# One transpose for the expert weights of four token tiles, and a shorter wait ahead of the transpose of the maxima

**Trace summary.** One profiled execution on the slowest core, in us unless ns is written; L12 is line 12 of the kernel. 1 busy time (PEld: TensorE's weight loads), 2 busy tenths in 40 slices (PEclk: granted clock), 3 DMA queues, 4 the chain that ended last, 5 costly groups with the idle time before them and its releaser, 6 DMA issues.

```text
span 392.0 us, 5819 instructions
## 1 busy us (share of the span) xinstructions
PE 356.9 (91%) x1800; PEld 284.9 (73%) x1800; DVE 259.6 (66%) x595; ACT 256.9 (66%) x651; POOL 217.9 (56%) x247
## 2 busy tenths in 40 slices
PE   2887886999999999999999999999999999999992
PEld 2566763768877878768867868767878877887881
DVE  4678566655676794855676894946637884584761
ACT  4764754756698956656699856656697756555651
POOL 4865862512678665312679665411678475666662
PEclk9998998999999999999999999999999999999998
DMA  6910001940210006530220006530220008551000
GB/s 201 263 56 1 1 0 45 254 135 23 69 72 0 2 28 204 131 99 15 78 71 3 27 28 168 154 102 12 80 81 0 28 28 225 177 180 39 28 0 27
DMA packets 27182, 30.74 MB, mean 78 GB/s; under 512 B 3048, under 2 KB 15824, under 8 KB 27152
## 3 DMA queue, kind: packets, MB, share of 16 engines
q1 hardware_dynamic: 26576, 30.24, 26.7%
q10 hardware_dynamic: 576, 0.13, 0.2%
HBM read 28.14 MB, written 2.23 MB: 77 GB/s over the span
## 4 chain that ended last, share of the span: by engine, by line
PE 65%; ACT 13%; DVE 11%; issue 5%; POOL 4%; POOLq 0%; DVEq 0%; ACTq 0%
PE SC L621 8%; PE UB L299 5%; PE GB L299 5%; PE UB L300 5%; PE UB L301 5%; PE GB L301 5%; PE GB L300 5%; PE DB L697 5%; PE DB L700 5%; PE DB L698 4%; ACT OT L851 3%; ACT E L910 3%; PE SC L588 2%; ACT Y L875 2%; PE SC L639 2%
## 5 line engine op out<-in xcount | busy, mean ns | idle before, releaser
L470 POOL TENSOR_TENSOR H_l<-work,H_h 128x512 fp32r<-128x512 f32 (+1 forms) x112 | 144.5, 1292 | 132.2 <-ACT H_h L935 114.3
L935 ACT ACTIVATE H_h<-work 128x512 fp32r<-128x512 f32 (+1 forms) x112 | 70.3, 628 | 19.9 <-DVE work L1282 16.1
L1269 DVE TENSOR_TENSOR work<-UB,WS 128x512 f32<-128x512 f32 x88 | 60.4, 687 | 32.1 <-PE UB L301 30.3
L941 ACT ACTIVATE GB<-GB 128x512 f32<-128x512 f32 x88 | 51.4, 588 | 30.1 <-PE GB L301 29.5
L1282 DVE TENSOR_TENSOR work<-work,GB 128x512 f32<-128x512 f32 x88 | 60.4, 687 | 7.1 <-issue 4.3
L299 PE MATMUL GB<-Y_h,Wg_h 128*128 128x512 f32 (+1 forms) x112 | 47.9, 428 | 0.9 <-DVE wT L1260 0.9
L299 PE MATMUL UB<-Y_h,Wu_h 128*128 128x512 f32 (+1 forms) x112 | 45.1, 403 | 2.5 <-DVE work L1284 1.7
L697 PE MATMUL DB<-H_h,Wd_h 128*128 128x512 f32 (+1 forms) x112 | 45.1, 403 | 0.5 <-ACT OF L949 0.5
L301 PE MATMUL GB<-Y_h,Wg_l 128*128 128x512 f32 (+1 forms) x112 | 44.8, 400 | 0.0
L700 PE MATMUL DB<-H_l,Wd_h 128*128 128x512 f32 (+1 forms) x112 | 44.2, 395 | 0.4 <-POOL H_l L470 0.4
L300 PE MATMUL GB<-Y_l,Wg_h 128*128 128x512 f32 (+1 forms) x112 | 44.5, 397 | 0.0
(11 more groups left out here) (224 smaller groups left out, 666.9 us busy)
## 6 DMA issues: line engine op xcount, KB each, us to landing
WS<-wT_rows SPq DMA_DIRECT2D x32, 256.0 KB, 4.0
WS<-wT_rows SPq DMA_DIRECT2D x16, 224.0 KB, 4.1
WS<-wT_rows SPq DMA_DIRECT2D x16, 192.0 KB, 3.7
WS<-wT_rows SPq DMA_DIRECT2D x16, 160.0 KB, 3.9
WS<-wT_rows SPq DMA_DIRECT2D x16, 128.0 KB, 4.1
out<-X SPq DMA_DIRECT2D x8, 256.0 KB, 2.3
X<-in_L_attn_x SPq DMA_DIRECT2D x3, 512.0 KB, 5.3
WS<-wT_rows SPq DMA_DIRECT2D x16, 96.0 KB, 3.4
```

The costliest lines, as they stand in the source:

```text
L470: nc.gpsimd.tensor_tensor(H_l[0:r, q, :], H[0:r, q, :], H_h[0:r, q, :].bitcast(F32), ALU.subtract).then_inc(lo_ready, 1)
L935: nc.scalar.activation(H_h[0:r, k % RING, :], H[0:r, k % RING, :], ACT.Copy).then_inc(hi_ready, 1)
L941: nc.scalar.activation(GB[s % 3][:, :], GB[s % 3][:, :], ACT.Silu).then_inc(s_ready, 1)
L1269: v.tensor_tensor(TU[:, s % 2, :], UB[s % 2][:, :], WS[:, w, :], ALU.mult).then_inc(u_used, 1)
```

**Timings so far.**

| what | before |
|---|---|
| time, median of 3 (range) | 395.92 us (394.83 to 396.49) |
| profiled execution: its own time, its span | 393.82 us, 392.0 us |
| busy PE / DVE / ACT / POOL | 91% / 66% / 66% / 56% |
| chain that ended last: PE, ACT, DVE | 65%, 13%, 11% |
| granted TensorE clock, mean | 0.987 of full speed |
| transposes of the expert weights (L652) | 32, median 0.272 us each |
| copies of the turned weights on DVE (L1260), 8x512 | 8, 0.67 us each |
| reduction of 128x128 out of PSUM on DVE (L1157) | 0.29 us |
| transposes of the maxima (L599) | 4, 0.27 us each; PE waited 2.0 us for them in all, 1.4 at the most |

**Computes.**

```python
# attention on layernorm(x), then x = x + layernorm(attention)
scores = jnp.where(causal, jnp.einsum('btd,bsd->bts', q, k) / scale, NEG_INF)
m = jnp.max(scores, axis=(-2, -1), keepdims=True)      # one maximum per sequence
e = jnp.exp(scores - m)
w = e / jnp.sum(e, axis=(-2, -1), keepdims=True)
a = jnp.einsum('bts,bsd->btd', w, v)
# experts on layernorm(x), then x = x + layernorm(y + shared)
topw, topi = jax.lax.top_k(jax.nn.softmax(xf @ gate_w.T), 2)
wdense[t, topi[t]] = topw[t] / topw[t].sum()           # T x 8
eo = jnp.einsum('eti,eih->eth', silu(xf @ wg[e]) * (xf @ wu[e]), wd[e])
y = jnp.einsum('te,eth->th', wdense, eo)
shared = silu(xf @ swg) * (xf @ swu) @ swd
```

**Modification.** The normalised weights `wn` are laid out with the four tiles of a half next to one another for each expert, so that one transpose of 32 columns replaces four of 8 columns. The turned weights then stand on 32 partitions of 128 columns in place of 8 partitions of 512, and the copy and the store to DRAM take this shape; the DRAM rows are as before. Apart from that, the transpose of the maxima waits for exponentials up to the last unit that uses its own PSUM bank (11 of 12 units with two banks, 7 of 12 with six), rather than for all of them.

```diff
-        wn = sb("wn", [P, NT, NE])
-        wT = sb("wT", [NE, T])
+        wn = sb("wn", [P, NH, NE, TPH])
+        wT = sb("wT", [NE * TPH, NH, P])
...
-                sp.dma_start(wT_rows[f, g], wT[:, g * HALF:(g + 1) * HALF]).then_inc(wT_stored, 16)
+                sp.dma_start(wT_rows[f, g].rearrange("e (t p) -> (e t) p", p=P), wT[:, g, :]).then_inc(wT_stored, 16)
...
             def max_row(b):
-                pe.wait_ge(exps_done, NU * (b + 1))
+                n = max(u for u in range(NU) if u % score_banks(b) == 0) + 1
+                pe.wait_ge(exps_done, NU * b + n)
                 pe.wait_ge(mx_ready, b + 1)
...
-                for t in range(TPH):
-                    last = nc.tensor.transpose(gate_bank(b, h)[0:NE, t * P:(t + 1) * P], wn[:, h * TPH + t, :], ident[:, :])
-                last.then_inc(wT_ps, 1)
+                nc.tensor.transpose(gate_bank(b, h)[0:NE * TPH, 0:P], wn[:, h, :, :].rearrange("p e t -> p (e t)"), ident[:, :]
+                                    ).then_inc(wT_ps, 1)
...
-                v.tensor_tensor(wn[:, :, :], wsel[:, :, :], grec[:, :, None].to_broadcast(full), ALU.mult
-                                ).then_inc(wn_ready, 1)
+                halves = "p (h t) e -> p h t e"
+                v.tensor_tensor(wn[:, :, :, :].rearrange("p h e t -> p h t e"), wsel[:, :, :].rearrange(halves, h=NH),
+                                grec[:, :, None].to_broadcast(full).rearrange(halves, h=NH), ALU.mult).then_inc(wn_ready, 1)
...
-                v.tensor_copy(wT[:, h * HALF:(h + 1) * HALF], gate_bank(b, h)[0:NE, :]).then_inc(wT_ready, 1)
+                v.tensor_copy(wT[:, h, :], gate_bank(b, h)[0:NE * TPH, 0:P]).then_inc(wT_ready, 1)
```

**Predicted.** The prediction took TensorE to bound the kernel in the expert steps. Savings of 1.6 + 0.9 + 0.5 = 3.0 us, cut to 2.3 for new waits, gave 393.6 us, with a range of 391.8 to 395.9.

**After the run.** Faster: a run takes 1.1% less time than it did.

| what | before | after |
|---|---|---|
| time, median (range), 4 runs each | 395.84 us (394.83 to 396.49) | 390.05 us (389.23 to 393.28) |
| profiled execution: its time, its span | 393.82 us, 392.0 us | 389.23 us, 387.4 us |
| transposes of the expert weights | 32 | 8, 0.27 us each |
| copies of the turned weights on DVE | 8 of 0.67 us | 8 of 0.27 us |

The ratio is 0.9893 with a 95% interval of 0.9858 to 0.9928: faster by 0.7 to 1.4%. The interval asks for care with the medians, which are 5.8 us apart: 1.07% of 395.84 is 4.2 us, and the spans of the two profiled executions differ by 4.6 us.

What follows compares the result with a forecast made beforehand.

Steps and rivals of the forecast that it cites:

- TensorE bounds the expert steps, so each removed transpose shortens the path by its pitch: Expert steps: TensorE products hardly wait, so three fewer transposes save about 0.26 us a group, 1.6 us for six.
- In the prologue two groups and both copies stand on the path, 0.9 us: Prologue's expert weights: TensorE idles until the second copy is out; 1.97 us should become about 1.0, saving 0.9.
- the shorter copies: DVE copies in the expert steps: from 0.67 us to about 0.3, counted as no gain because DVE has slack.
- The transpose of the maxima gains 0.5 us in the prologue and nothing later: Maxima: in the prologue the transpose starts 0.5 us earlier, no longer awaiting the last exponentials; last attention gains nothing.
- Some of it will be taken back, so 2.3 us of 3.0: Attention stretches and prologue: waits for VectorE and ScalarE and the prologue's loads cut the saving from 3.0 to 2.3 us.
- TensorE falls to its lower clock once more, 399 us: Woven steps: shifted engine order lowers TensorE's clock, which could cost 3 us, giving 399 us; chance of slower 0.09.

**Why the direction was right and the size too small.**

**The main cause: shorter work on the path of TensorE, 3.5 us of it.** Nine and eleven products that nothing reads were put into two idle times of the prologue, in both kernels; in the two traces TensorE's clock then rose and fell at the same times, and the spans were 392.2 us before the change and 388.6 after, 3.6 us apart. With the 32-column transposes alone the kernel took 391.59 us against 394.78 (ratio 0.993, interval 0.9902 to 0.9959). With the shorter wait for the maxima alone it took 394.08 (0.9984, interval 0.996 to 1.0007): its 0.5 us is read from the traces, and the times alone don't show it.

**"TensorE bounds the expert steps, so each removed transpose shortens the path by its pitch": right, but mis-sized.** A group is the transposes for one half of a sequence; six of the eight groups stand in the expert steps. The forecast divided the 0.35 us of a group by four, took 0.09 as the pitch, and counted 0.26 us for three removed transposes, 1.6 us for six groups. The next product starts 0.03 us behind a single transpose, so the last one of a group costs almost nothing and the three others about 0.11 each: 0.32 us a group, and 1.9 in all. The Trainium skill, "TensorE: Matmul & The Clock Gate", Part 2, step 1, says that the next weights load while the running matmul streams; the trace agrees, since the load for the following product starts at 328.88 us, as the transpose does, and the product itself at 328.90.

**"In the prologue two groups and both copies stand on the path, 0.9 us": right, but 0.2 too small, at 1.12.** The forecast put two transposes of 0.27 us and two copies of 0.3 at about 1.0 us, though they add up to 1.14. From the first transpose to the product that waits for the second copy it took 1.97 us and now takes 0.85: the second transpose starts 0.12 us behind the first, and copies of 128 columns on 32 partitions take 0.27 us (512 columns on 8 took 0.67). Elsewhere the shorter copies gave nothing that the traces show, as the forecast had it.

**"The transpose of the maxima gains 0.5 us in the prologue and nothing later": right.** It stands 0.14 us behind the maxima in place of 0.61, and in the last attention 0.31 behind the start of their reduction in both kernels.

**"Some of it will be taken back, so 2.3 us of 3.0": this step failed.** Next to nothing on the path was taken back: the start times of the same instructions in the two traces drift apart by 0.32 us at every group, and of the 1.92 us of six groups 1.81 are still there at the product behind the last one (2.78 us ahead of them, 4.59 behind them, 4.6 at the end of the span). The prologue's loads took nothing either: 2.78 us were saved at the product behind the copies, and 2.80 at the last product ahead of the next sequence's maxima (89.52 us before, 86.72 after). The deduction was made without a row that showed a wait behind the groups that could take it. The sum of the terms with their true sizes is 0.47 + 1.12 + 1.9 = 3.5 us: 0.7 of the 1.2 us that were missing is the deduction, 0.3 the transposes and 0.2 the prologue. These 3.5 us alone would have given 392.4 us, still inside the range of 391.8 to 395.9; what lay below the range came from the next point.

**The rest of the 5.8 us between the medians is not on that path, so far as the traces show: it lies in TensorE's clock, for which the forecast had a place only as a loss, and in first runs that came out high.** In the first trace of the kernel before, the granted clock was half (1.2 GHz) from 37.2 to 40.5 us, and 52 products took 7.67 us; after the change they took 6.04. That is 1.0 of the 4.6 us between those two traces, once a wait for ScalarE has absorbed its part. It is not the change's doing so far as the runs show: with the long wait put back the same products took 6.04 us too, and a half-speed stretch stood at 50.5 us instead. Seven of the eight traces have such a stretch between 37 and 54 us; only the first trace of the changed kernel has none, while its two others, with products that nothing reads, have one from 47.3 to 50.7 and from 49.7 to 53.1 us. Moreover, the first four runs of the kernel before had a median of 395.84 us; 25 later ones had 394.78 and 15 more 394.52, so about 1 us of the 5.8 was those four runs; no trace of them shows why. The forecast's lowest time, 391.8 us, lay 4.1 us under a median that was itself about a microsecond high.

**"TensorE falls to its lower clock once more, 399 us": did not happen.** The fall to half speed by the prologue's expert weights, which was there before, was there after the change as well, from 61.6 to 64.9 us, and the next one came at 382.4 us, behind TensorE's last instruction.

What stays open: how much of the 4.2 us that the ratio gives is due to the clock on average. The traces show where it falls in one execution of each kernel, not how often. The mean granted clock of each run bounds it in part: 0.983 over 40 runs of the kernel before, 0.986 over four of the changed one (two at 0.982 and 0.983, two at 0.989 and 0.990). By an estimate 0.003 of 390 us is 1.2 us at the most; this mean counts the time ahead of the clock's first rise as full speed, so it says nothing of that.

**What to carry to other kernels.**

Price a group of small TensorE instructions by the start of the first and the start of what follows the last, before and as it would be after, not by a share per instruction: the last of a group hides behind the next product. Where an engine has no waits behind a saving, don't discount the saving; look for the wait that could take it, and name it. When two traces differ by more than the changed instructions explain, line up the starts of the same instructions and read the granted clock where they drift, before crediting the change.

**What the runs showed of the hardware that was not expected.**

- TensorE's clock first rose to full speed at 16.2 to 17.2 us in four traces and at 22.4 to 23.1 us in four others, though all run the same instructions up to there. All four early ones are in the lower group of their kernel's times, all four late ones in the upper, some 2 us higher. The Trainium skill, "TensorE: Matmul & The Clock Gate", Part 1, says that the gate's observation runs on freely and does not start anew with the kernel, so that the point of change varies from run to run, by ±500 ns. These traces agree that it varies, but by over 6 us, and they do not show why.
- The half-speed stretch at the prologue's expert weights began near the end of an idle time of 2.9 to 3.0 us (0.6 us ahead of its end to 1.8 behind it) in six of six traces, and stood in neither of the two in which eleven products that nothing reads filled that time. The filling, with nine more such products earlier, made the kernel before faster: 392.95 us against 394.52, ratio 0.9955, interval 0.9935 to 0.9975. The changed kernel did not show this gain: 390.95 us with them (six runs, five of them in the upper group), 390.05 without (four runs).
- Filling the 2.55 us ahead of the second part of the attention product gave nothing (ratio 1.0003, interval 0.9981 to 1.0025). Where that time was left idle, the clock fell in the product behind it in one of four traces: not every idle time is followed by the lower clock.
- Ahead of the first rise the view of stretches gives a granted clock of 1.00. But products of 512 columns take 0.63 us there, as they do in the half-speed stretches, and 0.40 at full speed, so the clock is half.
